# A transformer layer with 16 experts, 4 per token: every expert on every token, against each expert on gathered blocks of its own tokens

**Trace summary.** The page is one execution under the profiler, slowest core; times in us unless marked ns, Lnnn a source line. Parts: engine busy times, 40 slices in busy tenths (PEclk is TensorE's granted clock), DMA queues, the critical chain, the costliest instruction groups (busy, mean ns, idle before and its releaser), DMA issues.

```text
span 6369.1 us, 74801 instructions; the slowest of 8 cores (6336.8 to 6369.1 us)
## 1 busy us (share of the span) xinstructions
PE 5674.8 (89%) x26760; PEld 2414.9 (38%) x26760; DVE 2395.6 (38%) x3322; ACT 1928.3 (30%) x2288; POOL 1077.8 (17%) x1161
## 2 busy tenths in 40 slices
PE   3984999989988599998998859999999977999899
PEld 2322444434422244443442224444443223444344
DVE  3476223321347523331135742333114673233300
ACT  2892111100289111110048811111005961111100
POOL 1063111100016211100003621110000360110000
PEclk9996999999999699999999979999999998999999
DMA  4011465456301256545620124653551013555443
GB/s 106 7 60 47 73 110 96 88 118 151 101 21 54 48 79 113 96 88 124 155 73 27 60 53 70 119 96 79 152 145 54 34 67 47 91 105 96 86 130 108
DMA packets 772657, 546.25 MB, mean 86 GB/s; under 512 B 541239, under 2 KB 679479, under 8 KB 771148
## 3 DMA queue, kind: packets, MB, share of 16 engines
q0 software_dynamic: 296752, 155.48, 19.1%
q1 hardware_dynamic: 81308, 285.33, 12.2%
q10 hardware_dynamic: 394240, 100.67, 8.0%
HBM read 524.37 MB, written 171.97 MB: 109 GB/s over the span
## 4 chain that ended last, share of the span: by engine, by line
PE 77%; DVE 8%; POOL 5%; ACT 4%; issue 4%; DMA 2%; DVEq 0%; ACTq 0%; POOLq 0%; SPq 0%
PE ps L1082 21%; PE ps L1099 21%; PE ps L1086 21%; PE ps L915 4%; ACT arena L507 3%; PE ps L966 3%; PE ps L948 2%; POOL arena L342 2%; PE ps L921 2%; POOL arena L345 1%; DVE arena L573 1%; DVE arena L574 1%; PE ps L1066 1%; DMA arena<-h_cache 1%; DMA arena<-uw 1%
## 5 line engine op out<-in xcount | busy, mean ns | idle before, releaser
L1082 PE MATMUL ps<-arena 128*128 128x512 bf16 x6144 | 1463.5, 381 | 50.0 <-DMA arena<-uw 50.0
L1086 PE MATMUL ps<-arena 128*128 128x512 bf16 x6144 | 1453.5, 379 | 0.0
L1099 PE MATMUL ps<-arena 128*128 128x512 bf16 x6144 | 1342.8, 381 | 75.7 <-DMA arena<-h_cache 75.7
L524 ACT ACTIVATE arena<-ps 128x512 bf16<-128x512 f32 x768 | 458.6, 597 | 2303.8 <-PE ps L1086 2303.8
L507 ACT ACTIVATE arena<-ps,arena 128x1024 bf16<-128x1024 f32 x1024 | 1053.9, 1146 | 45.3 <-PE ps L948 44.4
L1099 PEld LDWEIGHTS ps<-arena 128*128 128x128 bf16 x6144 | 601.1, 98 | 797.5 <-issue 89.1
L1082 PEld LDWEIGHTS ps<-arena 128*128 128x128 bf16 x6144 | 597.9, 98 | 793.8 <-issue 90.0
L1086 PEld LDWEIGHTS ps<-arena 128*128 128x128 bf16 x6144 | 602.1, 98 | 728.2 <-issue 5.9
L824 DVE TENSOR_TENSOR arena<-ps,arena 128x512 bf16<-128x512 f32 x512 | 354.2, 692 | 1128.9 <-ACT arena L524 1128.9
L966 PE MATMUL ps<-arena 128*128 128x512 bf16 x2048 | 624.4, 387 | 0.7 <-ACT arena L507 0.7
L838 DVE TENSOR_TENSOR arena<-ps,arena 128x1024 f32<-128x1024 f32 x64 | 78.4, 1224 | 1227.6 <-PE ps L1099 1227.6
(11 more groups left out here) (134 smaller groups left out, 3464.9 us busy)
## 6 DMA issues: line engine op xcount, KB each, us to landing
h_cache<-arena SPq DMA_DIRECT2D x192, 512.0 KB, 3.5
arena<-h_cache ACTq DMA_DIRECT2D x64, 1536.0 KB, 11.5
arena<-x SPq DMA_DIRECT2D x128, 512.0 KB, 4.5
x_cache<-arena SPq DMA_DIRECT2D x64, 512.0 KB, 2.9
arena<-gw POOLq DMA_DIRECT2D x64, 512.0 KB, 6.9
arena<-uw POOLq DMA_DIRECT2D x64, 512.0 KB, 9.0
arena<-dw POOLq DMA_DIRECT2D x64, 512.0 KB, 10.6
arena<-x_cache SPq DMA_DIRECT2D x64, 512.0 KB, 3.6
```

The source lines that it names most:

```text
L524: sc.activation(silu_scr[:, par, :], ps[:, 512 * par:512 * par + 512], AF.Silu).then_inc(f_si, 1)
L1082: te.matmul(ps[:, gc:gc + 512], wg[:, kc, c0:c0 + 128], lnF[:, kc, 512 * tb:512 * (tb + 1)], start=(kc == 0), stop=(kc == KC - 1))
L1086: mm = te.matmul(ps[:, uc:uc + 512], wu[:, kc, c0:c0 + 128], lnF[:, kc, 512 * tb:512 * (tb + 1)], start=(kc == 0), stop=(kc == KC - 1))
L1099: mm = te.matmul(ps[:, base + 512 * nh:base + 512 * (nh + 1)], h_ring[:, t % 2, kc, :], wd_sb[:, kc, 512 * nh:512 * (nh + 1)], start=(kc = ...
```

**Starting point.**

| | us |
|---|---|
| three runs | 6365.13, 6370.21, 6974.93 |
| median | 6370.21 |
| profiled execution, its own time | 6372.36 |
| its span (slowest of 8 cores) | 6369.1 |
| TensorE matmul busy | 5674.8 (89%) |
| VectorE busy | 2395.6 (38%) |
| ScalarE busy | 1928.3 (30%) |
| GpSimd busy | 1077.8 (17%) |
| share of the ending chain on TensorE | 77% |
| DRAM read, written by this core | 524.37 MB, 171.97 MB |

**Computes.**

```python
# x: (32, 2048, 1024)
x = x + attn(layernorm(x))            # softmax attention, output norm, residual
xf = layernorm(x)
shared = silu(xf @ sg.T) * (xf @ su.T) @ sd.T
topk_idx, w = route(xf)               # sigmoid scores; best 2 of 4 groups, then best 4 experts
combine = zeros(S, 16).at[arange(S)[:, None], topk_idx].add(w)
g = einsum('sc,ech->esh', xf, gate_w) # written densely: all 16 experts, all tokens
u = einsum('sc,ech->esh', xf, up_w)
hw = silu(g) * u * combine.T[:, :, None]
x = x + shared + einsum('esh,ehc->sc', hw, down_w)
```

**Change tried.** The shared expert still runs on all tokens, in two halves of 1024, with its hidden values kept on chip. The routed experts run on slots. From the chosen mask, products with a triangular and an all-ones matrix give each (token, expert) pair its rank, ranks give a slot number, and each expert's slots are padded to blocks of 128: 79 blocks always. The table from slot to token is again made by matmuls of one-hot matrices; these VectorE steps are issued between the shared expert's units. For each block GpSimd gathers 128 token rows (`xrow`, with the combine weights behind the features) and the expert's weights (skipped by an out-of-bounds index when the buffer holds that expert already), TensorE transposes the rows, runs gate and up with 128 tokens stationary, transposes the hidden values and runs down; ScalarE copies the 128 x 1024 result out and stores it to `ys` in DRAM. The blocks alternate with the second half of the shared expert. `combine` takes the residual plus shared result of a token tile and adds four rows per token by accumulating gathers, three tiles at a time, then stores `y`; for all but the last sequence it runs at the start of the next sequence, in front of and behind the small power needed by the softmax bias, and before `xa_tile`. All feed-forward weights are cast once, DRAM to DRAM, at the start.

```diff
+NB = T * 4 // 128 + E - 1          # 79 blocks
+NBA = (NB + 1) // 2
 # GpSimd
+            def combine(s, t0):
+                for t in range(t0, min(t0 + 3, NT)):
+                    r = t % 3
+                    if s > 0 or t >= 3:
+                        g.wait_ge(d_y[r], 16 * (ring_sum(NT, 3, r) * s + t // 3))
+                    g.dma_start(out=x12_ring[:, r, :], in_=acc_r3[:, t, :]
+                                ).then_inc(d_ca[r], 16)
+                for k in range(4):
+                    for t in range(t0, min(t0 + 3, NT)):
+                        r = t % 3
+                        n3 = ring_sum(NT, 3, r) * s + t // 3
+                        if k == 0:
+                            g.wait_ge(d_ca[r], 16 * (n3 + 1))
+                        else:
+                            g.wait_ge(d_cg[r], 16 * (4 * n3 + k))
+                        g.indirect_dma_start(
+                            out=x12_ring[:, r, :], out_offset=None, in_=ys[:, :],
+                            in_offset=bass.IndirectOffsetOnAxis(
+                                ap=tab_s[:, 4 * t + k:4 * t + k + 1], axis=0),
+                            compute_op=ALU.add).then_inc(d_cg[r], 16)
+                for t in range(t0, min(t0 + 3, NT)):
+                    r = t % 3
+                    n3 = ring_sum(NT, 3, r) * s + t // 3
+                    g.wait_ge(d_cg[r], 16 * (4 * n3 + 4))
+                    g.dma_start(out=y_r3[:, s * NT + t, :], in_=x12_ring[:, r, :]
+                                ).then_inc(d_y[r], 16)
...
             for s in range(n_seq):
                 if s > 0:
-                    g.wait_ge(g_d, s * NT)
+                    g.wait_ge(m_y, s * NB)
+                    combine_ready(s - 1)
                 g.memset(v1[:, :, :].rearrange("p t (a b) -> p (t a) b", b=192)
                          [:, :, 64:128], 1.0).then_inc(b_one, 1)
+                if s > 0:
+                    for t0 in range(0, 6, 3):
+                        combine(s - 1, t0)
...
                 g.wait_ge(n_bm, s + 1)
                 g.tensor_tensor(rs_t[0:1, 64:72], rs_t[0:1, 64:72], consts[0:1, 8:16],
                                 ALU.pow).then_inc(n_bs, 1)
+                if s > 0:
+                    for t0 in range(6, NT, 3):
+                        combine(s - 1, t0)
                 g.wait_ge(a_ab, s + 1)
                 g.wait_ge(k_done, 1)
                 xa_tile(s, 0)
...
+                for i in range(2):
+                    x_gather(s, i)
+                    gu_gather(s, i)
+                    dn_gather(s, i)
+                x_gather(s, 2)
+                for i in range(NB):
+                    if i + 3 < NB:
+                        x_gather(s, i + 3)
+                    if i + 2 < NB:
+                        gu_gather(s, i + 2)
+                    if 2 <= i + 1 < NB:
+                        dn_gather(s, i + 1)
+                    if s + 1 < n_seq and LN_AT <= i < LN_AT + NT:
+                        ln1_scale(s + 1, i - LN_AT)
+            combine_ready(n_seq - 1)
+            for t0 in range(0, NT, 3):
+                combine(n_seq - 1, t0)
 # TensorE
-                for u in range(NU):          # 64 shared units, 128 expert units of 16 matmuls
...
+                for u in range(NUH):
+                    unit_mm(u)
...
+                for i in range(-1, NB + 1):
+                    if i >= 0:
+                        for k in range(k0, items_before(i)):
+                            if k < 16:
+                                down_mm(k)
+                            elif k < 16 + NUH:
+                                unit_mm(NUH + k - 16)
                             else:
+                                down_mm(k - NUH)
+                        k0 = items_before(i)
+                    if i + 1 < NB:
+                        block_t(i + 1)       # 8 transposes
+                    if i >= 1:
+                        block_ht(i - 1)      # 2 transposes
+                    if 0 <= i < NB:
+                        block_gu(i)          # 8 matmuls of 512 columns
+                    if i >= 1:
+                        block_y(i - 1)       # 4 matmuls of 512 columns
```

More of the change, by code:

```diff
@@ L8 @@
 U8 = mybir.dt.uint8
+U32 = mybir.dt.uint32
 AF = mybir.ActivationFunctionType
@@ L23 @@
 KC = C // 128
-NKC_H = (SHID + E * EH) // 128
+NHC = SHID // 128
+NB = T * 4 // 128 + E - 1
+NBA = (NB + 1) // 2
+XW = C + 32
 RSQRT2 = float(2.0 ** -0.5)
@@ L254, in _ @@
                                      ).then_inc(d_xr[t % 2], 16)
[L255 to L265, removed]
-                                 ).then_inc(d_x1l[t % 2], 16)
[L267 to L270, removed]
+                    if t >= 0:
+                        sy.wait_ge(e_ln, n + 1)
+                        sy.dma_start(out=xrow_r3[:, t, 0:C // 2],
+                                     in_=lnx2[t % 2][:, :].bitcast(U32)
+                                     ).then_inc(d_xw[t % 2], 16)
@@ new lines, in _ @@
+                    if t == NTA:
+                        sy.wait_ge(p_ex, (s + 1) * NS)
+                        sy.wait_ge(p_pv, (s + 1) * NS)
+                        sy.wait_ge(d_pcs, 16 * 17)
+                        for hc in range(2):
+                            sy.dma_start(out=swg[:, hc, :], in_=sgu_r3[:, hc, :]
+                                         ).then_inc(d_sw[hc], 16)
+                        sy.dma_start(out=wd_sh[:, :, :], in_=sdn_r3[:, :, :]
+                                     ).then_inc(d_wd, 16)
@@ new lines, in _ @@
+                sy.wait_ge(e_ln, (s + 1) * NT)
+                sy.wait_ge(e_tr, (s + 1) * NT)
+                for l in range(2, 2 * NHC):
+                    if l >= 3:
+                        sy.wait_ge(s_gu, s * 2 * NUH + 2 * (l - 2))
+                    if l == NHC:
+                        sy.wait_ge(d_x1[0], 16 * 8 * (s + 1))
+                        sy.wait_ge(d_x1[1], 16 * 8 * (s + 1))
+                        x1_load(0)
+                        x1_load(1)
+                    sy.dma_start(out=swg[:, l % 3, :], in_=sgu_r3[:, l % NHC, :]
+                                 ).then_inc(d_sw[l % 3], 16)
+                    if l == NHC + 1:
+                        for t in range(8):
+                            acc_store(t)
+                            x1_load(t + 2)
@@ L271, in _ @@
+                for t in range(9):
+                    if t >= 1:
+                        acc_store(7 + t)
+                        if t < 7:
+                            x1_load(9 + t)
+                    if s + 1 < n_seq and t < 8:
+                        ln1_load(s + 1, 2 * t)
+                        ln1_load(s + 1, 2 * t + 1)
+                    if t == 8 and s + 1 < n_seq:
+                        sy.wait_ge(s_d, (s + 1) * 32)
                         sy.dma_start(out=wqk_sb[:, :, 0:512], in_=wqk_c3[:, :, 0:512]
@@ new lines, in combine_ready, with x_gather @@
+            def combine_ready(s):
+                for r in range(2):
+                    g.wait_ge(d_ac[r], 16 * 8 * (s + 1))
+                g.wait_ge(d_ys[0], 16 * (ring_sum(NB, 2, 0) * (s + 1)))
+                g.wait_ge(d_ys[1], 16 * (ring_sum(NB, 2, 1) * (s + 1)))
+            def x_gather(s, i):
+                n4 = ring_sum(NB, 4, i % 4) * s + i // 4
+                if i >= 4:
+                    g.wait_ge(m_w, s * NB + i - 3)
+                b = blk_of(i)
+                g.indirect_dma_start(
+                    out=xgw[:, i % 4, :], out_offset=None, in_=xrow[:, :],
+                    in_offset=bass.IndirectOffsetOnAxis(ap=tab_tok[:, b:b + 1], axis=0)
+                    ).then_inc(d_xg[i % 4], 16)
@@ L405, in _ @@
[L405 to L432, removed]
@@ L437, in _ @@
+            for r in range(3):
+                g.wait_ge(d_y[r], 16 * ring_sum(NT, 3, r) * n_seq)
         @blk.scalar
@@ L486, in _ @@
                     h = i % 8
+                    if i == 0 and s > 0:
+                        for r in range(2):
+                            sc.wait_ge(d_ac[r], 16 * 8 * s)
+                            sc.wait_ge(d_ys[r], 16 * ring_sum(NB, 2, r) * s)
                     if i == 0:
@@ new lines, in _ @@
+                for u in range(NUH):
+                    unit_silu(u)
+                    if u == NUH - 4:
+                        sc.wait_ge(r_mbk, s + 1)
+                        sc.dma_start(
+                            out=xrow_r3[:, :, C // 2:XW // 2],
+                            in_=r_cmb[:, :].bitcast(U32).rearrange(
+                                "p (t e) -> p t e", e=16)).then_inc(d_cm, 16)
+                k0 = 0
+                for i in range(NB + 1):
+                    for k in range(k0, items_before(i)):
+                        if 16 <= k < 16 + NUH:
+                            unit_silu(NUH + k - 16)
+                    k0 = items_before(i)
+                    if i < NB:
+                        k = s * NB + i
+                        gb = 512 * (i % 2)
+                        sc.wait_ge(m_gu, k + 1)
```

(151 more changed lines are left out.)

615 lines of the change are left out of this document (386 added, 229 removed).

**Forecast.** The prediction took TensorE's matmuls to bound the feed-forward stage. From 6370 us it took 1680 gained and added 290 for the bare combine and 400 for attention stalls, near 5380, so 5350 us, between 4950 and 5750.

**Effect.** Change in run time: -8.2%.

The changed kernel takes 5852.06 us (median of 4; 5835.05 to 6016.06) against 6370.59 us: a ratio of 0.918, 95% interval 0.9149 to 0.9211. It is faster, by 518 us, about half of what was forecast; the range ended at 5750 us.

The account below looks back on a forecast made before the run.

Parts of the forecast that it names:

- 1680 us for both: Feed-forward and routing: 8496 fewer matmuls (1835 us), routing stall mostly gone (152 us), transposes giving back some 310 us.
- The combine: Accumulating gathers per three-tile group: 45 to 50 us; 270 to 300 us bare at the end, about 400 us stalling later attentions.
- the forecast's sum: Whole kernel: 6370 - 1680 + 290 + 400, near 5380 us, put at 5350 if the combine pipelines better.
- matmuls set the pace of the blocks: Feed-forward stage: TensorE sets the pace, 0.216 us a matmul, 4608 matmuls a sequence before and 2484 after.
- The way to the other side: Routed blocks: three serial indirect transfers, 27 us a block, 2130 us a sequence, some 9000 us in all; slower given 0.05.
- The stretches with the routing: Ahead of feed-forward: TensorE's stall behind routing, 152 us in total, should mostly vanish as shared units run beside the table steps.

**Why the prediction was wrong: the right direction, half the gain.**

**The cause of the gain.** The kernel is faster because TensorE has 2484 instead of 4608 matmuls of 512 columns in each feed-forward stage. The stage fell from some 1065 us to 771 to 776 us in the first three sequences, and from 1051 to 669 us in the last, with the pace of a matmul unchanged (96 in 20.72 us before, in 20.89 us after). The four stages give 1251 us. The stretch ahead of them, where a stall of 152.4 us in total behind routing vanished, gives some 46 us a sequence more, read from the first one, which has no combine in front. That makes some 1434 us. The forecast had 1680 us for both, 381 us a sequence of it in the stage. The last sequence, which has no next layer norm in its stage, gained 382 us: the count was right where nothing else came in.

**The combine was sized right.** The forecast had 45 to 50 us for a group of three tiles, some 290 us bare at the end and 100 to 150 us of stall ahead of each later attention. A group took 49.5 us, the end 284 us, and a later sequence lost 112 us between its first projection and its first feed-forward matmul. Without the accumulating gathers ahead of attention, loads and stores left in place, these stretches fell from 565 to 452 us and the kernel by 351 us. GpSimd's residual work for attention stands behind the gathers in its queue, VectorE waits for it, then TensorE (292.3 us in three waits). The three stalls (336 us) and the end came to 620 us against the 690 us of the forecast's sum.

**What failed: the start was not in the sum.** The forecast's sum had no term for the start, which so stood at nothing. The change casts all feed-forward weights from DRAM to DRAM at the start, 49 transfers on GpSimd's queue, and the kernel's first work, the layer norm of the first sequence, loads its x on another queue. Until 411 us the DMA engines are 0.99 busy, VectorE waits 275.6 us for x, TensorE waits 363.6 us for the normalisation where it had waited 86.6 us, and the first projections begin at 411 instead of 133 us: 278 us lost. The Trainium skill, "DMA: Bandwidth & Descriptors", section "Issuing engines are not separate DMA queues", says that transfers of all issuing engines run on the same 16 DMA engines and interleave; this trace agrees, with the casts' queue at 86.4% of the engines and that of x at 10.8%. With the casts issued behind that layer norm the projections began at 132 us, but the kernel fell by 148 us only, since the same transfers then held up the x tiles that attention needs, and its exponentials spread over 427 instead of 289 us.

**What failed: the next layer norm was taken as free.** The forecast had no term for it either. Before, it ran inside the down projection, and TensorE never waited for it there. In the change it stands in 16 of the 79 blocks of the first three sequences, and its transposes wait in the same block for VectorE, GpSimd (behind a gather's issue) and ScalarE in turn. TensorE stood some 5.1 us in each, 244 us in all, and behind each wait its granted clock was 0.50 for a few microseconds (0.87 over these blocks, against 0.99 in the last sequence, which has no next layer norm). Such a block took 13.2 us on average against 6.5 us there: 102 to 107 us for each of three sequences, where the kernel before had 10 to 14. With the transposes one block later the wait all but vanished and the kernel fell by 148 us, half of this cost. In the trace of that run some 36 us a sequence of the rest are in every other block, where VectorE waits for a load of the residual (110.9 us in 15 waits) that SyncE issues behind the x loads of the next layer norm, and some 25 us are in the last blocks, where TensorE waits for gathered rows and weights. No run moved these loads and gathers, so the cause of the rest is read from waits and not shown.

**What was true only by accident: that matmuls set the pace of the blocks.** With half of the gate and up matmuls taken out the blocks kept their 7.33 us and the kernel took 17 us less only. A turn with a shared unit is a ring: a shared unit's matmuls, ScalarE's silu, VectorE's product, VectorE's two evictions for the block, the block's down matmuls. TensorE waits only 0.57 us in it, so its own work is nearly as long as that ring. With the block's evictions ahead of the product the turn fell to 6.60 us and the kernel by 97 us; halving the matmuls as well brought only 6.50 us and 34 us more. A count of matmuls priced the stage well because it came close to that ring, not because nothing else could set it.

**The way to the other side** took 9 us for each of three transfers of a block, one after another on GpSimd's queue. Their issue costs GpSimd 0.98 to 0.99 us each, and the landings overlap: three fit in a turn of 7.33 us, though single ones stand in the chain with 6.8 to 12.1 us. By its own numbers, some 1070 us more in each of four sequences, that way would have led to about 10,650 us and not 9000.

**Sum.** The forecast's terms added up to 5380 us, of which it made 5350. To the 5380 come 278 us of the start and 277 us by which the first three stages gained less than the last (88, 92 and 97 us, the next layer norm). The stretches with the routing gave 31 us more than forecast (183 instead of 152), and the combine cost 70 us less. 5380 + 278 + 277 - 31 - 70 is 5834, against 5833 us of the profiled execution.

**What to carry to other kernels.**

When work moves from every pass to "once at the start", ask what else waits for the DMA engines at the start, and whether the transfers fit beside it at all: moving them later can move the stall with them. When a small chain over several engines (statistics, scalar steps, normalise, transpose) leaves a long stage for a loop of short blocks, put its last step a block later than its first, and look at the queue that loads for it; otherwise the loop pays the chain's whole latency in every turn, here 5.1 us. Before counting matmuls for a loop, walk the ring of one turn through all in-order queues: here the place of two evictions was worth 0.73 us of a turn of 7.33 us, and half of the gate and up matmuls nothing before that move and 0.10 us after it.

**What the runs showed of the hardware.**

An indirect gather of 128 rows kept GpSimd for 0.98 to 0.99 us, whether the rows were 2 KB of features or 8 KB of weights, and an accumulating gather of 4 KB rows for 1.56 us. A round of three accumulating gathers of 512 KB took about 9.3 us, much as the 9.0 us to landing of one 512 KB cast load before. Until 411 us, with GpSimd's queue mostly casting from DRAM to DRAM, the 16 DMA engines were 0.99 busy and moved 133 GB/s on all queues together, where the routed blocks' gathers and stores reached 211 GB/s at a share of 0.66. TensorE's granted clock was 0.87 in blocks with a wait of some 5.1 us each and 0.99 in blocks without.
